# Input arrays stored by partition in rows of 8 to 32 KB, with another order of first loads and mask operations

**Profile.** How to read it: one execution, slowest core, us unless ns; L and a number is a source line. 1 busy time by engine, 2 the same in 40 slices (tenths; PEclk the granted TensorE clock), 3 DMA queues, 4 the chain that set the end, 5 groups by cost and what they waited for, 6 DMA issues and landing times.

```text
span 633.5 us, 9085 instructions; the slowest of 8 cores (621.8 to 633.5 us)
## 1 busy us (share of the span) xinstructions
PE 476.5 (75%) x3164; PEld 225.9 (36%) x3164; DVE 368.5 (58%) x781; ACT 326.6 (52%) x467; POOL 278.3 (44%) x273
## 2 busy tenths in 40 slices
PE   0559978887999999998888781499999999960000
PEld 0335543332444444344333341255555555530000
DVE  8527865646799979999566466421111111107885
ACT  0004218886788878887898442012222222224786
POOL 8000205566676767676667610222222222108870
PEclk9979969998999999999999895599999999995555
DMA  8999711672655739173471498534444444317996
GB/s 121 154 180 159 139 67 22 113 131 35 133 83 151 102 99 170 50 117 114 91 210 51 162 332 301 189 124 137 139 133 138 138 136 129 108 66 203 295 303 258
DMA packets 38562, 91.61 MB, mean 145 GB/s; under 512 B 3424, under 2 KB 13028, under 8 KB 38136
## 3 DMA queue, kind: packets, MB, share of 16 engines
q0 software_dynamic: 17840, 44.87, 37.4%
q1 hardware_dynamic: 20680, 46.17, 21.5%
HBM read 94.45 MB, written 35.39 MB: 205 GB/s over the span
## 4 chain that ended last, share of the span: by engine, by line
PE 40%; DVE 30%; ACT 12%; DMA 9%; POOL 5%; issue 4%; POOLq 0%
PE mp L906 21%; DMA XB<-xfm 5%; DVE AT L1250 5%; ACT ES L927 5%; DVE RS L1117 3%; PE pv L665 3%; DVE QP L1119 3%; DVE QP L1114 3%; PE mp_t L889 3%; PE wb L632 3%; DMA YC<-ys,RI 2%; POOL YA L596 2%; ACT LR L938 2%; DVE RS L1113 2%; DVE XP L1258 2%
## 5 line engine op out<-in xcount | busy, mean ns | idle before, releaser
L560 POOL TENSOR_TENSOR ES<-ES,CB 128x256 bf16<-128x256 bf16 (+1 forms) x160 | 145.6, 924 | 157.4 <-ACT ES L927 98.1
L927 ACT ACTIVATE ES<-sp 128x1024 bf16<-128x1024 f32 (+2 forms) x160 | 143.5, 957 | 34.6 <-PE sp L651 34.6
L906 PE MATMUL mp<-EW,XGT 128*128 x624 | 141.8, 381 | 0.1
L1025 ACT CAST YB<-mp 128x1024 bf16<-128x1024 f32 x39 | 39.5, 1014 | 138.9 <-PE mp L906 138.9
L1450 DVE COPY XGT<-mp_t 128x1024 bf16<-128x1024 bf16 x39 | 27.0, 692 | 128.5 <-PE mp_t L889 128.5
L580 POOL DMA_INDIRECT XG<-x1s,RI x39 | 37.0, 949 | 140.7 <-PE mp_t L889 102.3
L665 PE MATMUL pv<-ES,VB 128*128 128x512 bf16 (+2 forms) x448 | 85.8, 309 | 14.4 <-DVE AT L1250 14.4
L906 PEld LDWEIGHTS mp<-EW,XGT 128*128 128x128 bf16 x624 | 59.7, 98 | 65.7 <-issue 1.6
L632 PE MATMUL wb<-XB,WQ 128*128 128x512 bf16 x256 | 59.7, 380 | 6.1 <-DVE XT L1293 2.4
L1250 DVE TENSOR_TENSOR AT<-pv,LR 64x512 bf16<-64x512 f32 x64 | 43.8, 685 | 31.9 <-ACT LR L941 30.8
L651 PE MATMUL sp<-QP,KB 64*128 64x512 bf16 (+2 forms) x448 | 54.6, 311 | 1.3 <-ACT ES L927 1.3
(11 more groups left out here) (180 smaller groups left out, 616.5 us busy)
## 6 DMA issues: line engine op xcount, KB each, us to landing
ewb<-ewt POOLq DMA_DIRECT2D x6, 2048.0 KB, 18.0
EW<-ewb SPq DMA_DIRECT2D x6, 2048.0 KB, 15.0
ys<-YB SPq DMA_DIRECT2D x39, 256.0 KB, 2.1
XR<-xstd SPq DMA_DIRECT2D x16, 512.0 KB, 4.4
out<-SC SPq DMA_DIRECT2D x16, 512.0 KB, 6.1
XB<-xfm POOLq DMA_DIRECT2D x4, 1024.0 KB, 37.7
x1s<-AT SPq DMA_DIRECT2D x16, 256.0 KB, 6.4
EW<-ewt POOLq DMA_DIRECT2D x2, 2048.0 KB, 17.8
```

The source lines that it names most:

```text
L560: e.tensor_tensor(v, v, m, ALU.mult).then_inc(s_mask, 1)
L906: i = e.matmul(mp[a % 2][:, 512 * half:512 * (half + 1)], XGT[a % 2][:, 128 * ci:128 * (ci + 1)], EW[:, DynSlice(v + (1024 * ci + 512 * ha ...
L927: e.activation(dst, src, AF.Exp).then_inc(s_sr[n % 2], 1)
L1025: e.copy(YB[a % 2][:], mp[a % 2][:]).then_inc(s_yr, 1)
```

**Old kernel.**

- time, median of 3 runs (lowest to highest): 637.65 us (635.01 to 648.23)
- profiled execution: its time, span of the slowest core: 635.3 us, 633.5 us
- busy: TensorE, VectorE, ScalarE, GpSimd: 476.5, 368.5, 326.6, 278.3 us
- chain that ended last: PE, DVE, ACT, DMA: 40%, 30%, 12%, 9% of the span
- of which the transfers of XB from xfm: 5%
- DMA packets: 38562 for 91.61 MB; under 2 KB 13028

**Computes.**

```python
q = (x @ Wq + bq); k = (x @ Wk + bk); v = (x @ Wv + bv)   # 16 query heads, 4 key/value heads, 64 wide
q, k = _rope(q, sin, cos), _rope(k, sin, cos)
win = |i - j| <= 256
isg = zeros(l).at[global_positions].set(True)             # 4 positions
mask = win | isg[:, None] | isg[None, :]
probs = softmax(q k^T / 8 + where(mask, 0, -inf))
x1 = _layernorm(x + (probs @ v) @ Wo + bo)                # D = 1024
logits = x1 @ gate_w.T                                    # 8 experts
w, sel = top_k(logits, 2); w = softmax(w)
out = _layernorm(x1 + sum_e w_full[:, e] * (x1 @ expert_w[e].T))
```

**Modification.** The host stores xfm, wq, wk, wv, wo and the experts' weights by partition, so that what one partition receives in a transfer lies in one row of 8 to 32 KB of float32; the rope table is stored by chunks, and the kernel's own bf16 copy of the experts takes the same layout. Every transfer of those arrays then is a plain copy of rows. WQ keeps its two halves apart in SBUF, and RT its four chunks. The float table of the global positions moves into CF, which drops one load. GpSimd makes the iota right after issuing chunk 0, then waits until the first two chunks of the rope table and BVB have landed, and only then issues WV and chunk 1; SyncE issues the second rope chunk without waiting for chunk 0 of x. VectorE's five mask operations move from ahead of chunk 0 to between chunks 0 and 1.

```diff
@@ -206,26 +206,25 @@
     def dram_in(name, shape, dtype=F32):
         return nc.dram_tensor(name, shape, dtype, kind="ExternalInput")
 
-    xfm = dram_in("xfm", [D, L])
+    xfm = dram_in("xfm", [4, 128, 4096])
     xstd = dram_in("xstd", [L, D])
-    wq_d = dram_in("wq", [D, D])
-    wk_d = dram_in("wk", [D, 256])
-    wv_d = dram_in("wv", [D, 256])
-    wo_d = dram_in("wo", [D, D])
+    wq_d = dram_in("wq", [2, 128, 4096])
+    wk_d = dram_in("wk", [128, 2048])
+    wv_d = dram_in("wv", [128, 2048])
+    wo_d = dram_in("wo", [128, 8192])
     gw_d = dram_in("gwf", [128, 64])
-    ew_d = dram_in("ewt", [8, D, D])
+    ew_d = dram_in("ewt", [8, 128, 8192])
     cf_d = dram_in("cf", [128, CF_W])
     cb_d = dram_in("cb", [128, CB_W], BF16)
-    rope_d = dram_in("rope", [128, 4096], BF16)
+    rope_d = dram_in("rope", [4, 128, 1024], BF16)
     tt_d = dram_in("ttok", [L, 256], BF16)
     vg_d = dram_in("vgz", [80, 2048], BF16)
     bv_d = dram_in("bv", [1, 256])
     bvb_d = dram_in("bvb", [128, 256])
     bob_d = dram_in("bob", [128, D])
-    gpr_d = dram_in("gpr", [128, 4])
     gpi_d = dram_in("gpi", [4, 1], I32)
     x1_d = nc.dram_tensor("x1s", [L, D], BF16)
-    eb_d = nc.dram_tensor("ewb", [6, D, D], BF16)
+    eb_d = nc.dram_tensor("ewb", [6, 128, 8192], BF16)
     y_d = nc.dram_tensor("ys", [128 * NS, D], BF16)
     out_d = nc.dram_tensor("out", [L, D], F32, kind="ExternalOutput")
 
...
@@ -428,18 +426,14 @@
     def sync_program(e):
         e.dma_start(CF[:], cf_d[:]).then_inc(s_const, 16)
         e.dma_start(CB[:], cb_d[:]).then_inc(s_const, 16)
-        e.dma_start(GPI[:], gpi_d[:]).then_inc(s_gi, 16)
-        e.dma_start(GPR[:], gpr_d[:]).then_inc(s_gp, 16)
 
         def rope_chunk(c):
-            e.dma_start(RT[:].rearrange("p (a n) -> p a n", n=2048)[:, :, 512 * c:512 * (c + 1)],
-                        rope_d[:, :].rearrange("p (a n) -> p a n", n=2048)[:, :, 512 * c:512 * (c + 1)]
-                        ).then_inc(s_rope[c], 16)
+            e.dma_start(RT[:, 1024 * c:1024 * (c + 1)], rope_d[c, :, :]).then_inc(s_rope[c], 16)
 
 
         rope_chunk(0)
         e.dma_start(BVB[:], bvb_d[:]).then_inc(s_bvb, 16)
-        e.wait_ge(s_x[0], 16)
+        e.dma_start(GPI[:], gpi_d[:]).then_inc(s_gi, 16)
         rope_chunk(1)
         e.wait_ge(s_x[1], 16)
         e.dma_start(VGZ[:], vg_d[:]).then_inc(s_vz, 16)
...
@@ -456,8 +450,7 @@
 
         def converted_load(ex):
             e.wait_ge(s_eb[ex - 2], 16)
-            e.dma_start(EW[:, EWS * ex:EWS * (ex + 1)].rearrange("p (c n) -> p c n", n=1024),
-                        eb_d[ex - 2, :, :].rearrange("(c p) n -> p c n", p=128)).then_inc(s_ew[ex], 16)
+            e.dma_start(EW[:, EWS * ex:EWS * (ex + 1)], eb_d[ex - 2, :, :]).then_inc(s_ew[ex], 16)
 
         b, turn = TURN["v", 15]
         e.wait_ge(s_wf[b], turn + 1)
...
@@ -503,15 +496,11 @@
 
 
     def gpsimd_program(e):
-        def rows_first(dst, src, n):
-
-            return e.dma_start(dst.rearrange("p (c n) -> p c n", n=n), src.rearrange("(c p) n -> p c n", p=128))
-
         def x_chunk(c):
-            rows_first(XB[c][:], xfm[:, 512 * c:512 * (c + 1)], 512).then_inc(s_x[c], 16)
+            e.dma_start(XB[c][:], xfm[c, :, :]).then_inc(s_x[c], 16)
 
         def expert_load(ex):
-            rows_first(EW[:, EWS * ex:EWS * (ex + 1)], ew_d[ex, :, :], 1024).then_inc(s_ew[ex], 16)
+            e.dma_start(EW[:, EWS * ex:EWS * (ex + 1)], ew_d[ex, :, :]).then_inc(s_ew[ex], 16)
 
         def expert_convert(ex):
 
...
@@ -519,17 +508,19 @@
 
         def query_weights(half):
 
-            cols = slice(512 * half, 512 * (half + 1))
-            e.dma_start(WQ[:].rearrange("p (c n) -> p c n", n=1024)[:, :, cols],
-                        wq_d[:, cols].rearrange("(c p) n -> p c n", p=128)).then_inc(s_wq[half], 16)
-
-        rows_first(WK[:], wk_d[:, :], 256).then_inc(s_wk, 16)
+            e.dma_start(WQ[:, 4096 * half:4096 * (half + 1)], wq_d[half, :, :]).then_inc(s_wq[half], 16)
+
+        e.dma_start(WK[:], wk_d[:, :]).then_inc(s_wk, 16)
         x_chunk(0)
-        rows_first(WV[:], wv_d[:, :], 256).then_inc(s_wv, 16)
+        e.iota(ZR[:, :], [[1, 2048]], base=0, channel_multiplier=0,
+               allow_small_or_imprecise_dtypes=True).then_inc(s_iota, 1)
+
+        e.wait_ge(s_rope[0], 16)
+        e.wait_ge(s_bvb, 16)
+        e.wait_ge(s_rope[1], 16)
+        e.dma_start(WV[:], wv_d[:, :]).then_inc(s_wv, 16)
         e.dma_start(BRB[:], bv_d[:, :]).then_inc(s_bv, 16)
         x_chunk(1)
-        e.iota(ZR[:, :], [[1, 2048]], base=0, channel_multiplier=0,
-               allow_small_or_imprecise_dtypes=True).then_inc(s_iota, 1)
         e.wait_ge(s_gi, 16)
         e.indirect_dma_start(G4F[0:4, 0:1024], None, xstd[:, :],
                              IndirectOffsetOnAxis(ap=GPI[:], axis=0)).then_inc(s_xg, 16)
...
@@ -540,7 +531,7 @@
         query_weights(1)
         x_chunk(3)
         e.dma_start(GWS[:], gw_d[:, :]).then_inc(s_gw, 16)
-        rows_first(WO[:], wo_d[:, :], 1024).then_inc(s_wo, 16)
+        e.dma_start(WO[:], wo_d[:, :]).then_inc(s_wo, 16)
 
         def add_bo(t):
             r = row_buffer(t)
...
@@ -609,6 +600,10 @@
                 e.wait_ge(s_wr[b], turn)
             return b
 
+        def pair_weights(p, ci):
+            j = 4096 * (p // 4) + 512 * ci + 128 * (p % 4)
+            return WQ[:, j:j + 128]
+
         def keys(qc):
             for kc in range(2):
                 b = take(("k", kc, qc))
...
@@ -1096,25 +1090,15 @@
         step(e.reduce_sum(MS[0:80, 284:285], MS[0:80, 280:284], axis=AX))
         e.wait_ge(s_v, cv.n)
         step(e.tensor_scalar(MS[0:80, 285:286], MS[0:80, 284:285], 0.0, None, ALU.is_equal))
-        e.wait_ge(s_iota, 1)
-        step(e.tensor_scalar(ZR[:, :], ZR[:, :], CF[0:80, C_GP:C_GP + 1], None, ALU.subtract))
-        e.wait_ge(s_v, cv.n)
-        step(e.tensor_scalar(GCM[:, :], ZR[0:64, :], float(WIN), None, ALU.is_gt))
-        step(e.tensor_scalar(EGM[64:80, :], ZR[64:80, :], 0.0, MS[64:80, 285:286], ALU.is_equal, ALU.mult))
-        e.wait_ge(s_v, cv.n)
-        step(e.scalar_tensor_tensor(GCM[:, :], ZR[0:64, :], float(-WIN), GCM[:, :], ALU.is_lt, ALU.add))
-        e.wait_ge(s_v, cv.n)
-        step(e.tensor_scalar(GCM[:, :], GCM[:, :], MS[0:64, 285:286], None, ALU.mult))
-        e.wait_ge(s_v, cv.n)
 
         def rope(dst, raw, qc, turn):
 
             sw = RS[:, 1024 + 512 * (turn % 2):1536 + 512 * (turn % 2)]
             step(e.stream_shuffle(sw, raw, SHUF_MASK))
-            e.tensor_tensor(dst, raw, RT[:, 512 * qc:512 * (qc + 1)], ALU.mult).then_inc(s_rawr, 1)
+            e.tensor_tensor(dst, raw, RT[:, 1024 * qc:1024 * qc + 512], ALU.mult).then_inc(s_rawr, 1)
             rotated = cv.n
             e.wait_ge(s_v, rotated)
-            step(e.tensor_tensor(sw, sw, RT[:, 2048 + 512 * qc:2048 + 512 * (qc + 1)], ALU.mult))
+            step(e.tensor_tensor(sw, sw, RT[:, 1024 * qc + 512:1024 * (qc + 1)], ALU.mult))
             e.wait_ge(s_v, cv.n)
             return e.tensor_tensor(dst, dst, sw, ALU.add)
 
...
@@ -1160,6 +1144,17 @@
         e.wait_ge(s_bvb, 16)
         e.wait_ge(s_v1, 1)
         keys_values(0)
+
+        e.wait_ge(s_iota, 1)
+        step(e.tensor_scalar(ZR[:, :], ZR[:, :], CF[0:80, C_GP:C_GP + 1], None, ALU.subtract))
+        e.wait_ge(s_v, cv.n)
+        step(e.tensor_scalar(GCM[:, :], ZR[0:64, :], float(WIN), None, ALU.is_gt))
+        step(e.tensor_scalar(EGM[64:80, :], ZR[64:80, :], 0.0, MS[64:80, 285:286], ALU.is_equal, ALU.mult))
+        e.wait_ge(s_v, cv.n)
+        step(e.scalar_tensor_tensor(GCM[:, :], ZR[0:64, :], float(-WIN), GCM[:, :], ALU.is_lt, ALU.add))
+        e.wait_ge(s_v, cv.n)
+        step(e.tensor_scalar(GCM[:, :], GCM[:, :], MS[0:64, 285:286], None, ALU.mult))
+        e.wait_ge(s_v, cv.n)
         e.wait_ge(s_xg, 16)
         gs.tick(e.tensor_copy(G4B[:], G4F[:]))
         keys_values(1)
...
@@ -1520,6 +1515,7 @@
     cos_pl = np.cos(emb[:, PERM64])
     sin_pl = np.sin(emb[:, PERM64]) * SGN64[None, :]
     rope = np.concatenate([np.tile(cos_pl.T, (2, 1)), np.tile(sin_pl.T, (2, 1))], axis=1).astype(BF)
+    rope = np.ascontiguousarray(rope.reshape(128, 2, 4, 512).transpose(2, 0, 1, 3).reshape(4, 128, 1024))
     tt = np.concatenate([np.tile(cos_pl, (1, 2)), np.tile(sin_pl, (1, 2))], axis=1).astype(BF)
     tt = np.ascontiguousarray(tt)
 
...
@@ -1555,18 +1552,23 @@
     for h in range(16):
         vgz[row_head == h, h, 1 - h % 2, :] = 1.0
 
+    def by_partition(w):
+
+        return np.ascontiguousarray(w.reshape(8, 128, -1).transpose(1, 0, 2).reshape(128, -1))
+
     shared = {
-        "wq": Wq_p, "wk": Wk_p, "wv": np.ascontiguousarray(Wv), "wo": Wo_p, "gwf": gwf, "ewt": ewt,
+        "wq": np.stack([by_partition(Wq_p[:, 512 * h:512 * (h + 1)]) for h in range(2)]),
+        "wk": by_partition(Wk_p), "wv": by_partition(Wv), "wo": by_partition(Wo_p), "gwf": gwf,
+        "ewt": np.stack([by_partition(w) for w in ewt]),
```

(14 more changed lines are left out.)

**Effect.** The kernel needs nearly the same time, 0.45% less.

The changed kernel takes 633.41 us (median of 15 runs, lowest 631.11) against 636.04 us before in the same comparison; the ratio is 0.9955, with a 95% interval from 0.9938 to 0.9973. It is faster, by about 2.9 us, where a gain of 7.5 us, rounded up to a time of 629.5 us, was forecast. Ratios compare only executions in which neither half of the chip ran at a lower granted clock; medians count every execution.

A forecast was written before the change was run, and what follows sets the result against it. Loads, limited by the full DMA engines' small-piece rate, were taken to bound the start, then TensorE, nearly without gaps. Queries 7.5 us earlier gave 637.65 - 7.5 = 630 us, stated as 629.5, range 621 to 637.

The forecast's parts named there:

- the start that the gain was counted from: First queries on TensorE: forecast to start near 41 us instead of 48.7, a gain of 7.5 us.
- the forecast's own sum: Whole kernel: 637.65 us less the 7.5 us gained at the first queries gives 630 us, stated as 629.5.
- Long rows: Loads at the start: 8 KB pieces bring a fifth to a third more DMA rate; chunk 0 at 18 us, chunk 1 at 29.
- The wait: GpSimd's issue ahead of WV and chunk 1: no cost in the main estimate, which put chunk 1 at 29 us.
- the case against: Start: long pieces bring no rate, second chunk issued only after tables land, masks add on VectorE; queries 3 us later, 641 us.
- The masks: VectorE after chunk 0, from 28.7 to 36.3 us: chunk 1's keys, ready by 33 us, wait 3 us for rotation.
- Kept to the end: From the first queries TensorE runs nearly without gaps: the 7.5 us stays, and faster later weight loads gain nothing.

**Why the prediction named the right cause and too large a gain.**

The main cause of the measured outcome: the long rows bring the first queries forward by 7.5 us, and the new order gives back 5.1 of them, since GpSimd now waits for small tables before it issues the second chunk of x, which leaves the DMA engines idle, and VectorE's five mask operations now lie where chunk 1 lands. Of the 5.1 us, 3.1 lie ahead of the keys of chunk 1, 1.1 in these keys, which TensorE computes more slowly (5.17 us for 4.05), and 0.9 in TensorE's wait for VectorE. With the layouts changed and the old order kept, the queries started at 37.0 us in the mean of the cores (44.6 before) and the kernel took 627.92 us, 0.9826 (0.9763 to 0.9889) of before; with everything changed they started at 42.1 us, and it took 633.41 us, 0.9955.

**The step that failed is the start that the gain was counted from.** The forecast took the start of the first queries as 48.73 us before and 41 us after. Before, 48.73 us was the value of one core, the slowest of the profiled execution; the other seven started between 41.2 and 46.2 us, and the mean was 44.55. After, the mean was 42.1 us. Of the forecast difference (7.7 us, taken as 7.5) the base is 4.2 us too late and the end 1.1 us too early, which leaves the 2.4 us that the eight cores show. With the mean as its base, the forecast's own sum would have given 3.6 us.

The time is that of the slowest core, so one may ask whether the latest start is the right base after all. From latest to latest the start moved by 3.5 us (48.73 to 45.22), no nearer to 7.5; what was compared is one core's late start with a start that no late core was allowed for. And the latest core is not the same one each time: in 13 further executions of the kernel before, seven different cores were the slowest, core 7 of the page in one of them. The slowest ended 4.4 us behind the mean of the eight there, and 4.8 us in 13 executions of the changed kernel, while the mean span fell by 2.5 us (629.2 to 626.6): the time followed the mean. Taking one core's whole wait as the gain counts the bad luck of one execution.

That the end came within 1.1 us is in part luck. Chunk 1 was forecast for 29 us and came at 31.5, because of the wait that the forecast had not priced; the masks were to hold up the rotation of chunk 1's keys by 3 us, and TensorE waited 0.9 us for VectorE. The two errors have opposite signs.

**Long rows: right.** It was forecast that the full DMA engines would move a fifth to a third more in long pieces. With the layouts alone, chunk 0 came 3.8 us earlier (17.0 for 20.8 us), and the stretch from chunk 0 to chunk 1, in which WV, chunk 1 and a rope chunk of 256 KB are loaded in both kernels, took 11.4 us instead of 14.1: 1.75 MB at 161 GB/s instead of 130, a gain of 23%. All that the DMA engines moved in that stretch, other transfers with it, went from 155 to 185 GB/s in the mean of the cores, 19% more, at a DMA share of 1.1 and 1.0. With the old rows, the new order alone gives a ratio of 1.0016 (0.998 to 1.0052) and queries 1.7 us later, so the order has no part in the gain. The Trainium skill, "DMA: Bandwidth & Descriptors", section "Why small descriptors are slow (HBM only)", puts the loss of small pieces on a fixed cost of some 3 cycles for each packet, beside 32 bytes a cycle, and on 32 bytes of metadata for each operation, and calls joining descriptors worth it only up to 256 bytes. Without the 3 cycles, pieces of 512 B to 1 KB as here would go an estimated 9 to 19% faster by that page. The runs show 19 to 23%, for pieces that are converted on the way, and the measurement decides.

**The wait: missed.** The forecast had chunk 1 at 29 us and put no price on GpSimd's wait for the tables, except in the case against. The wait ended when the second rope chunk had landed, at 17.8 us on the profiled core, with chunk 0 there at 17.3, and WV was issued at 18.4: the DMA share was 0.31 from 15 to 21 us, and chunk 1 came at 31.5 us in the mean. Taking the three waits away brought it to 28.3 us.

**The masks: named, and their cost is bound up with the wait.** The forecast let the five mask operations give back some of the gain, as VectorE would be at them when chunk 1's keys are ready. That is what happens once chunk 1 is early: without the waits TensorE stood 4.1 us in the mean for VectorE in chunk 1's values, and the queries started at 41.6 us. With the waits chunk 1 is so late that the masks hide behind it (0.9 us). Each alone holds the queries near 42 us: without the waits they started 0.5 us earlier, with the masks back ahead of chunk 0 also 0.5, with both 5.6 us earlier, at 36.6 us, and the kernel took 625.43 us, 0.9866 (0.9825 to 0.9906) of before.

**Kept to the end: right, for a reason that was misread.** It was forecast that later loads gain nothing and that the start's gain stays, because TensorE runs nearly without gaps from the first queries on. It does not: on the profiled core of the kernel before it was busy for 457.5 of the 584.8 us from there to the end. The gain stays all the same. Queries 2.4 us earlier gave the last tile 3.0 us earlier and 2.6 us between the medians; queries 7.5 us earlier (layouts alone) gave 7.1 us at the last tile and 8.9 us between the medians.

**What to carry to other kernels.**

Before a wait in the page is taken as the price of a load, read the same start on every core: the page shows the slowest core, and that may be the one that the load treated worst. A wait put between two transfers to keep them apart can be paid for in idle DMA engines: here it ended 0.5 us after the transfer ahead of it had landed, and only then was the next one issued. That an earlier end would have cost nothing was not tested. When two changes each keep the same point late, undoing one shows almost nothing (0.5 us here, where both gave 5.6), so undo them together before calling either free.

**What the runs showed of the hardware that was not expected.**

The late chunk costs TensorE more than the wait. In the changed kernel the 16 matmuls of chunk 1's keys took 4.96 us or more on seven of the eight cores (5.17 in the mean), and 3.63 on the eighth; with the waits and the masks undone they took 3.6 on all eight. In the kernel before they were slow on six cores (5.09 in the mean), and with the layouts alone on two (4.05), which is 1.0 of the 7.5 us that the long rows brought. The granted clock of the profiled core was 0.55 from 33 to 39 us in the changed kernel, and 1.00 from 27 to 33 us where chunk 1 came early: the stretches of the changed kernel, and those of the kernel with both undone, follow.

```profile
33.00:39.00 6.00, 5.78 (x17) 2.17 (x17) 5.86 (x9) 0.69 (x1) 0.00 (x0) 0.55 0.99 178
```

```profile
27.00:33.00 6.00, 5.01 (x30) 2.65 (x28) 4.05 (x12) 1.37 (x2) 0.00 (x0) 1.00 1.02 172
```

A level of 0.5 is 1.2 GHz, and 1.00 is 2.4 GHz. Ahead of the slow keys TensorE had been idle for 3.6 us on that core, ahead of the fast ones for 0.9 us; but on one core of the kernel before it ran fast after 3.5 us of idle time and on another slowly after 2.0 us, so the length of the gap alone does not tell which. The masks act in the same way: without GpSimd's waits, on the core whose TensorE waited 4.43 us for VectorE, the 16 matmuls behind that wait took 3.60 us at a granted clock of 0.50, the 16 ahead of it 1.99 us. The Trainium skill, "TensorE: Matmul & The Clock Gate", section "What's actually happening", says that the throttled clock is the normal state, which activity releases; the rows agree as to the two levels.

The long rows did not speed up the conversion of an expert's weights from memory to memory (18.0 us before, 17.8 in the changed kernel, 20.0 with the layouts alone, means over the cores), while the plain load of the converted experts went from 14.8 to 12.6 us; no engine waits for either in the profiled cores.
